# Values matmuls of two neighbouring key tiles issued back to back, with four probability tiles

## The diff under test

The values steps of key tiles j-1 and j (j odd) stand one behind the other in the plan, at the place that was that of tile j alone. The ring of probability tiles has four tiles in place of three. In the cost model the second step of a pair carries no fixed cost, a column costs 1.71 ns in place of 1.79 ns, and a values step is ready when the probabilities of the second tile of its pair are. A parameter of the program sets the scratch memory of dynamic DMAs to 2048 bytes.

```diff
@@ -76,7 +76,8 @@
 SPLIT = ("q", "kv", "up")
 PIECES = {"q": DH, "kv": DH, "wo": 2, "up": DH, "down": MT}
 GATE_STEPS = 5
-PROBS = 3
+PROBS = 4
+TOGETHER = 2
 AHEAD = CHUNKS - 2
 SCALES = 6
 
@@ -146,7 +147,7 @@
             return max(when)
         if kind == "values":
             _, c, g, j = step
-            when = [self.get("probs", c, g, j)]
+            when = [self.get("probs", c, g, j - j % TOGETHER + TOGETHER - 1)]
             if j == 0 and (c, g) != (0, 0):
                 when.append(self.get("o", GROUPS * c + g - 1))
             if j == 0 and c:
@@ -216,7 +217,7 @@
                 del self.done[("probs", c, g, j)]
         elif kind == "values":
             _, c, g, j = step
-            self.pe = max(self.pe, ready) + 180 + 1.79 * columns(c, j)
+            self.pe = max(self.pe, ready) + (180 if j % TOGETHER == 0 else 0) + 1.71 * columns(c, j)
             self.done[("values", step[1:])] = self.pe
             if j == CT * (c + 1) - 1:
                 self.done[("o", GROUPS * c + g)] = self.on_act(CHUNK, self.pe) + HOP
@@ -338,7 +339,9 @@
     for u, (c, g, j) in enumerate(units):
         for h in range(GH):
             placed.append((u + h / GH, len(placed), ("scores", c, g, j, h)))
-        placed.append((u + VALUES, len(placed), ("values", c, g, j)))
+        if j % TOGETHER == TOGETHER - 1:
+            for k in range(j - TOGETHER + 1, j + 1):
+                placed.append((u + VALUES, len(placed), ("values", c, g, k)))
     for n, (c, g) in enumerate(rounds):
         begin, end = start[(c, g)], start[(c, g)] + CT * (c + 1)
         pieces = []
@@ -1266,7 +1269,7 @@
         "cond": np.asarray(L0_c).T, "w_mod": np.asarray(L0_wmod),
     }
     arrays = {name: np.ascontiguousarray(a) for name, a in arrays.items()}
-    nc = bacc.Bacc("TRN2", target_bir_lowering=False, num_devices=1)
+    nc = bacc.Bacc("TRN2", target_bir_lowering=False, num_devices=1, dynamic_dma_scratch_size=2048)
     args = [nc.dram_tensor(name, a.shape, mybir.dt.from_np(a.dtype), kind="ExternalInput").ap()
             for name, a in arrays.items()]
     out = nc.dram_tensor("out", (B, S, D), F32, kind="ExternalOutput").ap()
```

## The computation

```python
def block(x, c):                                   # x: (2, 2048, 256)
    sa, ca, ga, sb, cb, gb = modulation(silu(c) @ wmod)   # ga, gb kept at least 0.25 in size
    h = layernorm(x) * (1 + ca) + sa
    q, k, v = h @ wq.T, h @ wk.T, h @ wv.T         # 16 heads / 4 / 4 of 16 channels
    att = softmax(where(causal, q k.T / 4, -inf))  # 2048 x 2048 for each of the 16 heads
    x = x + ga * ((att @ v) @ wo.T)
    h = layernorm(x) * (1 + cb) + sb
    return x + gb * (relu(h @ W1 + b1) @ W2 + b2)  # 256 -> 1024 -> 256
```

## Where the time went without the edit

| | before |
|---|---|
| time, median of 3 runs | 1238.21 us (1237.57 to 1241.44) |
| span of the profiled execution | 1236.3 us |
| TensorE matmuls busy | 1160.9 us, 94% of the span |
| VectorE busy | 852.0 us, 69% |
| ScalarE busy | 767.9 us, 62% |
| GpSimd busy | 208.1 us, 17% |
| values matmuls (L1140) | 2560 records, 304.7 us busy, mean 548 ns of one |
| mean granted TensorE clock | 0.970 |
| share of TensorE in the chain that ended last | 78% |

### Its profile

One profiled execution on the slowest core, in us unless ns is written; L12 is line 12 of the kernel. 1 busy time (PEld: TensorE's weight loads), 2 busy tenths in 40 slices (PEclk: granted clock), 3 DMA queues, 4 the chain that ended last, 5 costly groups with the idle time before them and its releaser, 6 DMA issues.

```text
span 1236.3 us, 19173 instructions
## 1 busy us (share of the span) xinstructions
PE 1160.9 (94%) x6720; PEld 524.6 (42%) x6720; DVE 852.0 (69%) x2251; ACT 767.9 (62%) x1583; POOL 208.1 (17%) x355
## 2 busy tenths in 40 slices
PE   5489999999999999999798899999999999999978
PEld 4133444543444433333573244454444443333357
DVE  3678877878788788840328887787877888887010
ACT  3265775478664777778415477647776556876842
POOL 3643221112010010010202423100211010110020
PEclk9598999999999999999898899999999999999999
DMA  5530040004000000000514204000130000000000
GB/s 161 114 68 2 1 66 1 18 2 60 6 1 10 10 2 1 2 1 1 104 21 120 36 2 65 1 10 9 27 39 1 10 10 1 1 2 1 2 17 17
DMA packets 32112, 31.52 MB, mean 25 GB/s; under 512 B 4368, under 2 KB 31248, under 8 KB 32016
## 3 DMA queue, kind: packets, MB, share of 16 engines
q1 hardware_dynamic: 31200, 28.72, 12.2%
q10 hardware_dynamic: 816, 1.58, 0.4%
HBM read 10.10 MB, written 4.19 MB: 12 GB/s over the span
## 4 chain that ended last, share of the span: by engine, by line
PE 78%; ACT 8%; DVE 6%; DMA 3%; issue 2%; POOL 1%; SPq 1%; DVEq 0%; ACTq 0%; POOLq 0%
PE psum L1140 20%; PE psum L1156 19%; PE psum L1120 17%; PE psum L1238 9%; ACT probs L902 4%; PE psum L1100 4%; PE psum L1102 3%; PE psum L1101 3%; PE psum L1223 2%; DMA q_stack<-part 2%; DVE scratch L985 2%; DVE row_max L981 2%; ACT xn L910 1%; ACT hT L939 1%; DMA xs<-x 1%
## 5 line engine op out<-in xcount | busy, mean ns | idle before, releaser
L902 ACT ACTIVATE probs<-psum 128x512 f32<-128x512 f32 (+3 forms) x1280 | 607.5, 538 | 348.9 <-PE psum L1120 346.8
L981 DVE TENSOR_REDUCE row_max<-psum 128x1 f32<-128x512 f32 x768 | 506.7, 686 | 87.2 <-PE psum L1156 85.0
L1156 PE MATMUL psum<-k_stack,q_stack 96*128 96x512 bf16 (+3 forms) x1280 | 405.7, 360 | 30.2 <-DMA q_stack<-part 15.9
L1120 PE MATMUL psum<-q_stack,k_stack 98*128 98x512 bf16 (+3 forms) x1280 | 387.2, 353 | 4.0 <-ACT probs L902 2.1
L1140 PE MATMUL psum<-probs,values 128*32 128x512 f32 (+3 forms) x2560 | 304.7, 548 | 2.4 <-POOL probs L864 1.3
L985 DVE CUSTOM_DVE_ANT_0 scratch<-psum,causal 128x128 bf16<-128x128 f32 (+3 forms) x512 | 242.6, 485 | 63.1 <-PE psum L1156 60.1
L864 POOL TENSOR_SCALAR_AFFINE_SELECT probs<-probs 128x256 f32<-128x256 f32 x256 | 105.0, 411 | 841.3 <-ACT probs L902 840.3
L1156 PEld LDWEIGHTS psum<-k_stack,q_stack 96*128 96x128 bf16 x1280 | 112.5, 98 | 304.0 <-DVE row_max L981 112.1
L1120 PEld LDWEIGHTS psum<-q_stack,k_stack 98*128 98x128 bf16 x1280 | 121.2, 98 | 180.4 <-ACT probs L902 104.1
L1238 PE MATMUL psum<-wdown_g,relu 128*128 128x256 f32 x512 | 125.4, 381 | 0.0
L1238 PEld LDWEIGHTS psum<-wdown_g,relu 128*128 128x128 f32 x512 | 94.8, 190 | 17.9 <-DVE ctx_tok L1072 1.7
(11 more groups left out here) (90 smaller groups left out, 635.1 us busy)
## 6 DMA issues: line engine op xcount, KB each, us to landing
q_stack<-part SPq DMA_DIRECT2D x96, 128.0 KB, 4.4
xs<-x SPq DMA_DIRECT2D x8, 512.0 KB, 5.1
out<-xs SPq DMA_DIRECT2D x16, 256.0 KB, 2.1
k_stack<-part SPq DMA_DIRECT2D x48, 64.0 KB, 2.8
wdown_g<-w_down SPq DMA_DIRECT2D x2, 1024.0 KB, 9.1
relu<-w_mod ACTq DMA_DIRECT2D x1, 1024.0 KB, 6.8
probs<-w_up SPq DMA_DIRECT2D x1, 1024.0 KB, 9.9
relu<-w_mod ACTq DMA_DIRECT2D x1, 512.0 KB, 4.1
```

The lines of the kernel that those rows point to most:

```text
L902: nc.scalar.activation(probs[:, u % PROBS, h, first:], psum[:, SCORE_BANKS[n % RING], first:], ACT.Exp, scale=SCALE).then_inc(s_exp, 1)
L981: nc.vector.tensor_reduce(to, psum[:, bank, :], AX_X, ALU.max).then_inc(s_max_free, 1)
L1120: nc.tensor.matmul(psum[:, SCORE_BANKS[n % RING], first:], k_stack[0:SHIFT_ROWS, g, slices(j)], q_stack[0:SHIFT_ROWS, c % 2, GH * g + h, f ...
L1156: nc.tensor.matmul(psum[:, MAX_BANKS[n % RING], 0:wide], q_stack[0:ROWS, c % 2, GH * g + m, slices(i)], k_stack[0:ROWS, g, k * CHUNK:k * C ...
```

## Forecast, written ahead of the run

The prediction took TensorE to bound the attention stages. From 35 us of removed switches it took 11 us given back, 24 us net, and forecast 1214 us, with a range of 1199 to 1235 us.

## Measured

The edit cost 2.3% of the run time.

| | before | changed |
|---|---|---|
| time, median | 1237.89 us (1236.91 to 1241.44, 4 runs) | 1267.74 us (1267.16 to 1267.94, 4 runs) |
| ratio | | 1.023, 95% interval 1.0211 to 1.0249 |
| span of the profiled execution | 1236.3 us | 1266.2 us (its time: 1267.94 us) |
| mean granted TensorE clock | 0.970 | 0.962 |

The account below looks back on a forecast made before the run.

Parts of the forecast that it names:

- 35 us saved: Switches between scores or max matmuls and values matmuls: 35 us counted of at most 42, start and turn being less TensorE-bound.
- TensorE sets the pace in the attention stages: Attention stages: TensorE matmuls busy 219.38 of 220 us and 205.10 of 210, so removing TensorE time shortens the kernel.
- Entering and leaving a values step costs 0.26 us together: Values steps on TensorE: 0.15 us fixed plus 0.11 us on the max matmuls behind, about 0.26 us per entry and exit.
- The pairs stand back to back: Values steps of both batches: 160 pairs, each saving one entry and exit of 0.26 us, at most 42 us.
- Longer absence from the other engines costs 0.07 us a pair, 11 us: Attention pairs: TensorE gives VectorE and ScalarE nothing for nearly 2 us instead of 1; 0.07 us a pair, 11 us back.
- The prediction's sentence on the other side: VectorE and ScalarE idle 0.3 us per pair, TensorE later waits: 48 against 35 us, about 1251 us; slower had chance 0.09.

## Review

### Why the prediction was wrong

The main cause of the measured outcome, 1267.74 us against 1237.89 us: the new order of the steps brought 29.5 us of additional waits of TensorE and 6.9 us of lower clock, and saved 6.5 us of entries and exits of values steps, where the prediction had 35 us saved, 11 us given back and nothing for the clock. Of the waits 27.6 us stand in front of scores matmuls, which now come in bursts behind longer breaks and meet a ring of three banks; 2.4 us arose before the first step whose place had changed and belong to the scatter of the start. These sums take the time from the start of each TensorE step to the start of the next and subtract what its columns need at full clock.

**TensorE sets the pace in the attention stages: right.** With exponentials and row maxima over half their columns the kernel before still took 1208.53 us, 31 us less, and 984.7 us of it are what the columns of TensorE's steps need. All of the difference between the two kernels is in what stands between these steps and in the clock.

**Entering and leaving a values step costs 0.26 us together: nearly right.** All such gaps of the trace give 0.095 + 0.145 = 0.24 us for a single step. A pair saves 0.23 us, since 0.03 us stay between its two steps and leaving it costs 0.121 us. Where all 160 pairs are adjacent, 37 us were saved; the prediction had at most 42 us.

**The pairs stand back to back: wrong, and this is the first step that failed.** The prediction took this from the description of the change. Of 80 pairs in a batch the built order has 15 adjacent ones; in the others maxima or scores stand between. The change gives both values steps the same place, but `make_plan` spreads the row maxima over the steps in proportion to TensorE's time, so those that fall due during the first values step are placed between the two; and `fit` keeps values, scores, maxima and fills in separate queues and takes the one that can start first, by place among equals. Nothing there holds a pair together. So 6.5 us were saved. When the ordering was made to take both steps at once, entries and exits fell by 37 us, and the kernel still took 1263.01 us against 1239.26 us, as waits rose by 49.3 us and the lower clock cost 12.6 us more.

**Longer absence from the other engines costs 0.07 us a pair, 11 us: right in kind, wrong in size; the second step that failed.** That was the price for TensorE giving the other two engines nothing for nearly 2 us instead of 1. The kernel with this alone (the old order of everything else, each even values step held back to stand before the odd one) took 1272.13 us against 1238.98 us: 67.6 us of new waits over 160 pairs, 0.42 us a pair, six times the 0.07 us, against 0.23 us saved. The prediction set three banks full of work, 1.6 us of exponentials and 2 us of row maxima, against a block of nearly 2 us, as if the rings were full when the block began and TensorE could catch up for nothing afterwards. In the last round of a sequence ScalarE was idle for 1.31 us at each pair, and six scores in a row then ran at its pace. The prediction's sentence on the other side had the mechanism, with 0.3 us a pair and 1251 us, but a chance of only 0.09 for a slower kernel.

**Are these waits for the other engines' work?** More than half of them, for pairs in the old order. With exponentials and row maxima over half their columns (0.38 and 0.42 us in place of 0.61 and 0.69 us) the additional waits were 29.5 us instead of 67.6 us, and the pairs won 3 us (1205.10 against 1208.53 us) instead of losing 33. The shorter work was not zero, and the rings were still three banks deep. How much of the rest is this work and how much the way to the other engine and back, no run measured.

**Where the change itself loses.** The changed kernel has neither the saving nor the old spacing. Its pairs have maxima in the middle, so the stretch without a scores matmul is longer still: in chunks 2 and 3 the time from one scores matmul to the next is over 2.1 us 73 times (30 times before). In the same chunks ScalarE's idle time that lies over values steps grew from 41 to 96 us, while its other idle time shrank from 155 to 126 us. After such a break the scores come in a burst, and they meet three banks: TensorE's waits in front of scores grew from 21.7 to 49.3 us, and of these 27.6 us 22.7 stand in front of the fourth to eighth scores matmul behind a break of over 1.5 us (9.1 us before, 31.8 us changed). The number of such steps grew too, from 347 to 569. In front of the first three, for which the ring has banks, the waits were 6.5 us before and 9.1 us changed.

The length of the exponentials is only a part of this. With exponentials over half their columns the changed order took 1259.78 us against 1228.62 us for the old one, again 31 us more: the additional waits in front of scores were 16.2 us instead of 27.6 us, but in front of maxima fewer were saved, and the lower clock cost 13.5 us more instead of 6.9 us. No run shortened the row maxima in the changed order, and none took the bursts out of it, so that they make most of its loss is read from the traces and not isolated by a run.

One long wait can be named. In the changed order the last statistics of a layer norm stand one step ahead of the last scores step of a round, where they stood eleven steps behind it before. GpSimd went by that order: it first waited for VectorE's variance and only then made the mask, and TensorE waited for the mask. With all pairs adjacent these statistics stand behind that scores step again, and the wait is not there. The changed kernel's timeline:

```profile
464.49 0.64 PE L1143 MATMUL psum<-probs,values 128*32 128x256 f32 x8
...
465.43 0.16 DVE L1025 TENSOR_SCALAR var_eps<-mv 128x4 f32<-128x4 f32 x1
...
465.68 1.03 POOL L809 TENSOR_TENSOR rstd<-var_eps,mhalf 128x4 f32<-128x4 f32 x1 [2.19 <-DVE var_eps L1025]
...
466.93 0.41 POOL L867 TENSOR_SCALAR_AFFINE_SELECT probs<-probs 128x256 f32<-128x256 f32 x1
...
467.49 0.42 PE L1143 MATMUL psum<-probs,values 128*32 128x128 f32 x8 [2.36 <-POOL probs L867]
```

It happens in both sequences, 2.5 us each, and each time TensorE's clock was then at its lower level for 3.4 us, which cost another 1.7 us. The round with the wait and the one behind it took 3.0 and about 1.4 us longer, in both sequences: 9 of the 30 us. Here is the stretch behind the wait, with a mean granted clock of 0.58, since the lower level began at 468.4 us, though TensorE was busy throughout:

```profile
467.80:471.20 3.40, 3.40 (x16) 1.61 (x12) 1.54 (x3) 3.23 (x7) 0.00 (x0) 0.58 0.00 0
```

**What was not the cause.** The ring of four probability tiles alone took 1240.54 us against 1239.26 us (ratio 0.999 to 1.0039). With the old prices in the cost model the changed kernel took 1266.14 us against 1239.26 us, as slow as with the new ones.

### What to carry to other kernels

Before pricing a reordering, look in the built program whether the steps really stand where the description says: a planner with other queues can put something in between. An engine in order that feeds two others through shallow rings pays for each longer absence twice, once when the others run dry and again when it catches up at their pace; price a block of work against the ring's content at that moment and against the burst behind it, not against the average busy share (in 300 to 520 us 68% for ScalarE and 81% for VectorE here). And when steps move, follow every engine's own order, as one mask behind an unrelated wait cost TensorE 2.5 us and its clock.

### What the runs showed of the hardware

- The cost of changing between matmuls on the full array and the four 32-column groups of the values steps is very even: 0.095 us on entry and 0.145 us on leaving, 0.121 us behind a longer block, 0.03 us between two such steps. In the kernel before, the first weight load of a values step behind another step starts at most 0.03 us ahead of its matmul, in all 318 cases, and the first load of a scores or max step behind a values step 0.004 to 0.005 us ahead, in all 294. The entry costs about one load of a values step (108 ns mean in the page before). The Trainium skill, "TensorE: Matmul & The Clock Gate", Part 3: Packing small matmuls — row/col tiling, says that a weight load is pulled ahead of running matmuls when it targets a row group not in conflict or the background weight buffer; the trace agrees for scores and max steps that do not stand behind a values step, whose loads start 0.21 us ahead in the median, under the matmul before, and it shows no such overlap where the stream goes into a values step or comes out of one.
- After 2.4 us without a matmul TensorE's clock stayed at 2.4 GHz for 0.9 us in the first sequence and 0.3 us in the second, and then went down to 1.2 GHz for 3.4 us, while it was busy again. In the profiles the kernel before has 76 us at the lower level, the changed one 97 us, the same with the old prices in the cost model 92 us, and the one with all pairs adjacent 107 us.
